# Graph attention layers: the minimum of indicator and mask over one tile or over two

### What does this kernel compute?

```python
Wh = (h @ W).reshape(b, n, H, HD).transpose(0, 2, 1, 3)
e1 = jnp.einsum('bhnd,d->bhn', Wh, a1)
e2 = jnp.einsum('bhnd,d->bhn', Wh, a2)
e = e1[:, :, :, None] + e2[:, :, None, :]
e = jnp.where(adj_mask == 0, -jnp.inf, e)
e = jnp.where(e >= 0, e, ALPHA * e)
attn = jax.nn.softmax(e, axis=-1)
h_prime = jnp.einsum('bhij,bhjd->bhid', attn, Wh)
```

### Which lines change?

`positive` takes a range of tiles instead of one. It waits for the ramp of the last tile of the range, takes the minimum over all of them in one instruction, and counts `pos_ready` up by the number of tiles. Of head 0, tiles 0 and 1 stay single; tiles 2 to 7 and those of heads 1 to 7 are taken in pairs. Of head 1, four tiles instead of three now stand ahead of the last split of the values.

```diff
-            def positive(b, head, j):
+            def positive(b, head, j0, j1):
 
-                dve.wait_ge(ramp_ready, b * RAMPS + T - COMPARED + head * T + j + 1)
-                here = pos[:, head % 2, j, :]
-                dve.tensor_tensor(here, here, mask_t[:, j, :], ALU.min).then_inc(pos_ready, 1)
+                dve.wait_ge(ramp_ready, b * RAMPS + T - COMPARED + head * T + j1)
+                here = pos[:, head % 2, j0:j1, :]
+                dve.tensor_tensor(here, here, mask_t[:, j0:j1, :], ALU.min).then_inc(pos_ready, j1 - j0)
...
-                positive(b, 0, 0)
+                positive(b, 0, 0, 1)
                 split(b, 1, 0)
-                positive(b, 0, 1)
+                positive(b, 0, 1, 2)
                 split_last(b, 1, 0)
                 scaled_values(b, 1, 1)
-                for j in range(2, T):
-                    positive(b, 0, j)
+                for j in range(2, T, 2):
+                    positive(b, 0, j, j + 2)
                 split(b, 1, 1)
-                for j in range(0, 3):
-                    positive(b, 1, j)
+                for j in range(0, 4, 2):
+                    positive(b, 1, j, j + 2)
                 split_last(b, 1, 1)
                 run_sum()
                 for head in range(HEADS):
-                    for j in range(3 if head == 1 else 0, T if head else 0):
-                        positive(b, head, j)
-                        if head and j == SUM_AFTER:
+                    for j in range(4 if head == 1 else 0, T if head else 0, 2):
+                        positive(b, head, j, j + 2)
+                        if head and j + 1 == SUM_AFTER:
                             sum_head(b, head - 1)
```

### Where does the old version spend its time?

One profiled execution on the slowest core, in us unless ns is written; L12 is line 12 of the kernel. 1 busy time (PEld: TensorE's weight loads), 2 busy tenths in 40 slices (PEclk: granted clock), 3 DMA queues, 4 the chain that ended last, 5 costly groups with the idle time before them and its releaser, 6 DMA issues.

```text
span 1971.4 us, 33207 instructions
## 1 busy us (share of the span) xinstructions
PE 1359.1 (69%) x11811; PEld 1019.1 (52%) x11843; DVE 1436.9 (73%) x4182; ACT 1131.2 (57%) x1545; POOL 1072.6 (54%) x959
## 2 busy tenths in 40 slices
PE   0002687786868687787768687787768788786875
PEld 0001466566546466466556465466555566555643
DVE  6734557997689857897589857897679855884476
ACT  1100445964578635864578636774568735973685
POOL 2777777447748367447748467456757477100000
PEclk9999898887888888888888889888888889897988
DMA  5543243104521244113521243113531142000000
GB/s 162 144 72 72 48 61 105 21 19 105 84 63 35 84 57 107 23 22 102 83 67 31 85 58 106 25 23 97 84 70 28 28 62 53 11 12 1 1 1 11
DMA packets 73915, 114.51 MB, mean 58 GB/s; under 512 B 16723, under 2 KB 50646, under 8 KB 73686
## 3 DMA queue, kind: packets, MB, share of 16 engines
q0 software_dynamic: 29696, 60.88, 18.8%
q1 hardware_dynamic: 43990, 50.95, 7.8%
HBM read 103.37 MB, written 8.39 MB: 57 GB/s over the span
## 4 chain that ended last, share of the span: by engine, by line
PE 36%; DVE 29%; ACT 19%; issue 10%; POOL 4%; DVEq 0%; DMA 0%; SPq 0%; ACTq 0%; POOLq 0%; another core or an unknown queue 0%
PE ps_a L876 7%; ACT pos L600 7%; DVE pos L1279 7%; PE ps_a L946 5%; PE ps_e L808 5%; POOL gathered L424 4%; ACT vp_sb L586 3%; PE ps_e L898 3%; ACT h L527 3%; PE ps_n L924 3%; PE ps_a L913 2%; DVE best_in L1062 2%; DVE gathered L1166 2%; PE ps_m L959 2%; PE ps_m L924 2%
## 5 line engine op out<-in xcount | busy, mean ns | idle before, releaser
L424 POOL DMA_INDIRECT gathered<-feature_table,idx x832 | 944.3, 1135 | 434.7 <-issue 248.2
L600 ACT ACTIVATE pos<-ps_e,big_dst 128x1024 bf16<-128x1024 f32 x552 | 566.4, 1181 | 39.7 <-PE ps_e L808 27.0
L946 PE MATMUL ps_a<-vp_sb,pos 128*128 128x102 bf16 x4096 | 275.0, 234 | 157.3 <-DVE v_sb L1357 81.7
L946 PEld LDWEIGHTS ps_a<-vp_sb,pos 128*128 128x128 bf16 x4096 | 248.2, 112 | 200.5 <-issue 137.8
L1279 DVE TENSOR_TENSOR pos<-pos,mask_t 128x1024 bf16<-128x1024 bf16 x512 | 323.4, 683 | 18.2 <-ACT pos L600 17.4
L418 POOL TENSOR_TENSOR all_out<-all_out,recip 128x1024 f32<-128x1024 f32 x8 | 15.5, 1934 | 428.9 <-DVE recip L1376 428.9
L876 PE MATMUL ps_a<-vp_sb,pos 128*128 128x129 bf16 x3072 | 207.7, 232 | 50.4 <-DVE pos L1300 45.8
L876 PEld LDWEIGHTS ps_a<-vp_sb,pos 128*128 128x128 bf16 x3072 | 191.1, 103 | 65.2 <-DVE pos L1300 61.2
L1166 DVE TENSOR_TENSOR gathered<-gathered 128x128 f32<-128x128 f32 (+2 forms) x256 | 128.2, 521 | 60.8 <-DMA gathered<-feature_table,idx 56.4
L1326 DVE CUSTOM_DVE_ANT_0 pos<-ps_e,pos 128x1024 f32<-128x1024 f32 x64 | 77.6, 1213 | 128.9 <-ACT pos L659 127.2
L808 PE MATMUL ps_e<-h_t,src_bc 128*128 128x512 f32 x288 | 143.2, 620 | 0.0
(11 more groups left out here) (174 smaller groups left out, 2327.6 us busy)
## 6 DMA issues: line engine op xcount, KB each, us to landing
adj_sb<-in_adj SPq DMA_DIRECT2D x32, 1024.0 KB, 5.3
gathered<-feature_table,idx POOLq DMA_INDIRECT x832
xin<-in_x SPq DMA_DIRECT2D x8, 512.0 KB, 5.4
x<-in_x SPq DMA_DIRECT2D x8, 512.0 KB, 4.6
feature_table<-h SPq DMA_DIRECT2D x8, 512.0 KB, 3.8
out_x<-xres SPq DMA_DIRECT2D x8, 512.0 KB
over_rows<-feature_table,over_idx POOLq DMA_INDIRECT x96
w_sb<-in_w SPq DMA_DIRECT2D x1, 128.0 KB
```

The lines of the kernel that those rows point to most:

```text
L424: pool.indirect_dma_start(out=out, out_offset=None, in_=tables[parity], in_offset=bass.IndirectOffsetOnAxis(ap=index, axis=0)).then_inc(do ...
L600: act.activation(pos[:, head % 2, j, :], wide_e[head % 2 if g else 1], ACT.Relu, bias=big_dst[:, j, head:head + 1], scale=STEEP).then_inc( ...
L946: last = pe.matmul(tiles_a[:, t, 0:6 * W], pos[:, head % 2, j, rows(t)], vp[1][:, j, head, :, :].rearrange("p k w -> p (k w)"), start=(j = ...
```

### How fast was the old version?

| what | value |
|---|---|
| median of 3 runs | 1971.71 us (1970.92 to 1971.86) |
| profiled execution, its own time | 1973.16 us |
| span of the profiled execution | 1971.4 us |
| busy share: TensorE / VectorE / ScalarE / GpSimd | 69% / 73% / 57% / 54% |
| chain that ended last: TensorE, VectorE, ScalarE, issue, GpSimd | 36%, 29%, 19%, 10%, 4% |
| minima of line 1279 | 512, busy 323.4 us, mean 683 ns, 7% of the chain |
| ramps of line 600 | 552, busy 566.4 us, mean 1181 ns, 7% of the chain |
| 366 to 403 us: VectorE, TensorE, ScalarE busy | 36.59, 29.21, 30.28 of 37 us |
| 403 to 415 us: VectorE, TensorE, ScalarE busy | 11.71, 11.86, 10.13 of 12 us |
| granted TensorE clock, share of full speed | 0.878 over the run |

### What did the forecast say?

VectorE was taken to set the pace in the middle of the fourth layer, ScalarE in the last element. Net +0.3 us for each of six elements, half absorbed, plus 0.5 us gave +1 to +2 us: 1972.5 us, range 1965.5 to 1979.

### Faster or slower?

The edit cost 1.3% of the run time.

With the change the kernel takes 1998.29 us (median of 4 runs, 1997.12 to 1999.82) against 1971.78 us before (4 runs): a ratio of 1.0131, 95% interval 1.0118 to 1.0143. It is 26.5 us slower. The profiled execution took 1998.88 us, its span is 1997.1 us.

What follows compares the result with a forecast made beforehand.

Steps and rivals of the forecast that it cites:

- no measurable change: Whole kernel: time within 0.2% of before, chance 0.44, against 0.26 for faster and 0.30 for slower.
- The saving of a pair: VectorE's minima, fourth layer: merging two removes one instruction's fixed part, 0.15 us less 0.08 us overlap, an estimated 0.07 us.
- the pairs' gain: Behind a batch element's first sum: 25 pairs save 1.7 us, of which some 1.1 us were expected to count.
- The delay at head 1: Last split of the values waits for tile 3's ramp: 2.0 us late, 0.6 us come back, 1.4 us lost.
- The sum: Net 1.4 - 1.1 = +0.3 us for six elements, half absorbed, plus 0.5 us in the last: +1 to +2 us.
- Where the delay falls in front of waits it is absorbed: Six elements' net +0.3 us each, +2 us: where the delay meets waits it costs nothing, put at half.
- In the last element ScalarE sets the pace: Last element: 28 ramps fill 28.49 us without a gap, so nothing is won and the last pair ends 0.5 us later.
- The strongest way to the other side: All 1.7 us count and waits behind head 1's split absorb the delay wholly: 10 us faster, 1962 us; faster had 0.26.

### Why the kernel got slower, and why the prediction was wrong

The forecast was 1972.5 us, range 1965.5 to 1979, no measurable change the likeliest; measured were 1998.29 us.

The main cause is not the pair but the place of tile 3 of head 1. Because tiles 2 and 3 are now one instruction, tile 3 has to be ready before VectorE may do the last split of the values, and ScalarE makes its ramp only behind a copy. With that order alone, every minimum still single, the kernel took 1995.2 us, 23.1 us more than before; with 30 of the 31 pairs of an element kept and only tile 3 put back behind the split it took 1974.3 us, 2 us more than before, which is hardly clear of noise.

The loss has two parts of about the same size, read from the profiled executions. The held-back split itself costs 1.3 to 1.6 us by the first sum of head products, 12.1 us over all eight elements. The other part is what it sets off in six of them, 1.8 us each between the sums of heads 2 and 3, 10.8 us: head 2's products start 0.96 us late and take 5.49 us instead of 3.87, as a stretch at the lower of TensorE's two clock levels (1.2 instead of 2.4 GHz) now falls on them, with a granted clock of 0.69 over the products instead of 1.00; the next element's linear products behind them end 2.6 us later; and VectorE, which before arrived just as they were ready, waits 1.8 to 1.9 us for them. With the change whole and that wait taken away, by doing a part of the neighbour search ahead of it, the kernel took 1978.6 us: 19.7 us came back. Of these some 12.6 us lie between heads 2 and 3. The rest lies behind them, where a further wait for linear products, at head 6, was gone too and head 4 ran at full clock. That wait of 0.5 to 0.9 us isn't due to tile 3: it is there with tile 3 put back, and 0.3 us at most with single minima.

Point by point:

- The saving of a pair was forecast at 0.07 us from a line through two sizes. Right: three pairs take 3.48 us, of which the last alone 1.21, so one takes 1.135 us where two singles take 1.20. VectorE wins 0.27 us per head of four pairs wherever it sets the pace. The Trainium skill, page "VectorE: DVE Perf Modes", section "The TRN2 errata — SBUF-src ops pay a fixed extra latency per instruction", says the same in general; an estimate from its 58 cycles at 0.96 GHz would be 0.060 us, this case's is 0.065 us.
- Of the pairs' gain, 1.1 us per element were forecast to count. Too much: with tile 3 put back, the kernel gained 0.8 to 1.1 us per element from the sum of head 0 to that of head 5 and lost 0.5 to 0.9 us again to head 7, where VectorE waits for TensorE. The kernel was 2 us slower than before and not 6.6 us faster. With the waits for linear products of six elements gone as well it took 1974.4 us.
- The delay at head 1 was forecast at 2.0 us for the split, at 364.5 us, and 1.4 us net. Right for the net delay, which by the first sum is 1.3 to 1.6 us per element. The split did start at 364.40, but that it came so close has some luck in it: this layer began 0.35 us earlier in the profile, and counted from there the split was 2.3 us late. The sum took six elements and the last one. The seventh was left out of it, and lost 3.1 us.
- "Where the delay falls in front of waits it is absorbed, which I put at half." This is the step that failed, and it failed in sign. The sum treated the delay as an amount that is either paid once or forgiven. It wasn't asked what stands close behind VectorE in TensorE's program and what VectorE asks back from there. The trace of before shows it: linear products ready at 392.23 us, taken over at 392.36, hardly more than the hand-over itself takes. With no margin any slip of TensorE becomes a wait. Nothing was absorbed, and 1.8 us per element were added between heads 2 and 3.
- "In the last element ScalarE sets the pace", and only 0.5 us are lost. Too small: the last element lost 2.9 us, 1.9 of them up to its first sum, again at the held-back split. The pace of ScalarE holds from head 2 on, where the lag stands still at 25.27 us, and the last pair did cost 0.44 us.
- The strongest way to the other side, 10 us faster with the delay absorbed wholly, failed with both steps: the delay wasn't absorbed, and even without it the pairs' 0.27 us per head didn't reach the end.

What stays open: why the slow stretch of the clock lies in head 1 before and in head 2 when VectorE runs 1 to 2 us late. That it is worth 1.6 us at this place is borne out by one element of the kernel with single minima and tile 3 ahead of the split, in which head 2 ran at full speed and no time was lost there. That it hangs on the longer idle time before head 2 alone is refuted: with 1.7 us of extra products there, the idle time fell to 1.68 us and the product stayed at 5.5 us. The Trainium skill, page "TensorE: Matmul & The Clock Gate", section "What's actually happening", says that the clock follows how busy TensorE has been lately; that filling idle time before head 4 brought its products from 6.17 to 3.88 us agrees, that filling it before head 2 changed nothing is not explained by it here. With the wait for linear products taken away the kernel was still 6.6 us slower than the kernel before, measured beside it. The profiled executions differ by 3.7 us, and all of that arises in the last two elements, which have no search to put in between: up to the seventh element's first sum the kernel is 0.2 to 0.6 us ahead at the first sum of every element. The other 2.9 us lie between this execution and the medians and weren't traced.

### What carries over to other kernels?

When two instructions become one, the new one waits for the later of two inputs and keeps whatever stands behind it in that engine's program waiting too; so look at what is next in the program, here a split that TensorE's next product and VectorE's own first sum need, and let pairs begin so that none straddles it. A delay on one engine isn't a fixed price: before calling it absorbed, look in the trace for hand-overs with almost no margin (ready at 392.23, taken at 392.36 without a wait), since there the other engine's lateness comes back as a wait in every round. Such a hand-over is made robust by moving independent work ahead of it, which took back 19.7 us here. With tile 3 put back it took away 6.6 us of waits and gave nothing, since VectorE then waited longer for TensorE's products of the last head (18.9 instead of 15.2 us) and lost the rest in the layers that follow. Removing a wait pays only where the engine waited for isn't the pace a little further on.

### What did the runs show of the hardware?

The place of TensorE's slow stretches mostly repeats from element to element and changes with a shift of 1 to 2 us in another engine's work. Of heads 1 to 3 it was head 1 in the kernel before (in all of elements 0 to 5) and head 2 in the kernel after (in all six). With single minima and tile 3 ahead of the split there were two such stretches, in heads 1 and 2, in five elements, and a longer one in head 1 alone in the second element. Products of one head take 3.0 us at full clock with all tiles ready, 3.9 with the last ones awaited, 4.8 to 5.5 us where the granted clock is 0.65 to 0.70 over them, and 6.2 us at the lower level throughout. Shortening the idle time ahead of the stretch by 1.5 us left it in place at head 2 (3.19 to 1.68 us). At head 4 the stretch was gone (2.84 to 1.32 us of idle time in the first element), but in most elements head 7 then took longer, up to 5.7 us at 0.56 instead of 5.35 us at 0.68. The kernel's time changed in neither case.
